# Keys, values and the weighted value of a time-mixing stage read from PSUM by VectorE

### Which function is being tuned?

```python
xk = x * time_mix_k + shifted * (1.0 - time_mix_k)      # likewise xv, xr; x is layer-normed first
k, v = einsum('bsd,ed->bse', xk, Wk), einsum('bsd,ed->bse', xv, Wv)
r = sigmoid(einsum('bsd,ed->bse', xr, Wr))
def step(carry, kv):                                    # scanned over the 512 positions
    aa, bb, pp = carry
    kk, vv = kv
    ww = u + kk
    p = maximum(pp, ww)
    e1, e2 = exp(pp - p), exp(ww - p)
    out = (e1 * aa + e2 * vv) / (e1 * bb + e2)
    ww2 = w + pp
    p2 = maximum(ww2, kk)
    e1b, e2b = exp(ww2 - p2), exp(kk - p2)
    return (e1b * aa + e2b * vv, e1b * bb + e2b, p2), out
x = x + einsum('bsd,ed->bse', r * wkv, Wo)
```

### What was edited?

Key and value stay in the PSUM banks that TensorE writes (banks 2 and 3, or 7 and 4, by the batch's parity) and VectorE reads them there; the receptance has bank 6, the product of weight and value is written to bank 5. ScalarE's two copies are gone. The matmuls run in the order key, receptance, value, with waits of their own: the key's for the differences of the batch two before, the receptance's for the tanh, the value's for the last product with the earlier value. All rounds are written out, for all engines.

```diff
@@ -835,6 +835,11 @@
     front_inverses(pool, m, f.ahead)
+def rwkv_banks(b):
+    n = b[1] % 2
+    return 2 + 5 * n, 3 + n
+
+
 def rwkv_tensor(pe, nc, m, s, f, stage):
     pe.wait_ge(f.weights_mixed, 6)
@@ -842,13 +847,16 @@
         if new:
             h = new[1] % 2
             after_it, before = m.xt[:, h, 1:S + 1], m.xt[:, h, 0:S]
+            k_bank, v_bank = rwkv_banks(new)
             transpose_batch(pe, nc, m, s, new, stage)
             xt_ready(pe, s, new, stage)
-            if new[1]:
-                pe.wait_ge(f.k_kept, count(new, 1, 0))
             if late:
-                pe.wait_ge(f.vr_kept, count(late, 2, 2))
-            for n, bank in enumerate((2, 3 + h, 5 + h)):
+                pe.wait_ge(f.less, count(late, 2, 2))
+            for n, bank in ((0, k_bank), (2, 6), (1, v_bank)):
+                if n == 2 and now:
+                    pe.wait_ge(f.r_kept, count(now, 1, 1))
+                if n == 1 and late:
+                    pe.wait_ge(f.terms, count(late, 1, 1))
                 pe.matmul(m.bank[bank][:, :], f.w_now[:, n, :], after_it, start=True, stop=False)
                 pe.matmul(m.bank[bank][:, :], f.w_before[:, n, :], before, start=False, stop=True).then_inc(f.kvr, 1)
         if late:
@@ -858,7 +866,7 @@
                 last = pe.matmul(m.bank[1][:, t * P:(t + 1) * P], f.rw[:, t * P:(t + 1) * P], f.wo[:, :], start=True, stop=True)
             last.then_inc(f.out, 1)
-    rounds(pe, body, 4)
+    rounds_unrolled(body, 4)
 def rwkv_scalar(act, nc, m, s, f, stage):
@@ -871,9 +879,8 @@
             h = now[1] % 2
             if done:
                 act.wait_ge(f.mixed, count(done, 1, 1))
-            act.wait_ge(f.kvr, count(now, 3, 3))
-            act.activation(f.vr[:, h, 0, :], m.bank[3 + h][:, :], ACT.Copy).then_inc(f.vr_kept, 1)
-            act.activation(f.vr[:, h, 1, :], m.bank[5 + h][:, :], ACT.Tanh, scale=0.5).then_inc(f.vr_kept, 1)
+            act.wait_ge(f.kvr, count(now, 3, 2))
+            act.activation(f.tanh_r[:, h, :], m.bank[6][:, :], ACT.Tanh, scale=0.5).then_inc(f.r_kept, 1)
         if late:
             act.wait_ge(f.below, count(late, 1, 1))
             act.activation(f.log[:, :], f.den[:, :], ACT.Ln).then_inc(f.logs, 1)
@@ -884,13 +891,8 @@
             act.wait_ge(f.less_pool, count(now, 2, 2))
             act.activation(f.e[:, h, 0, :], f.d[:, 0, :], ACT.Exp, bias=f.decay[:, 1:2]).then_inc(f.exps, 1)
             act.activation(f.e[:, h, 1:4, :], f.d[:, 1:4, :], ACT.Exp).then_inc(f.exps, 1)
-        if new:
-            if late:
-                act.wait_ge(f.less, count(late, 2, 2))
-            act.wait_ge(f.kvr, count(new, 3, 1))
-            act.activation(f.k[:, new[1] % 2, :], m.bank[2][:, :], ACT.Copy).then_inc(f.k_kept, 1)
-
-    rounds(act, body, 4)
+
+    rounds_unrolled(body, 4)
 def rwkv_vector(dve, nc, m, s, f, stage):
@@ -898,27 +900,31 @@
     steps = Steps(dve, f.steps, 3)
     ahead = Steps(dve, f.ahead_steps, 3)
     u = f.first[:, :]
+    ev = m.bank[5][:, :]
     def body(new, now, late, done):
         if late:
             h = late[1] % 2
-            v, tanh_r = f.vr[:, h, 0, :], f.vr[:, h, 1, :]
+            v, tanh_r = m.bank[rwkv_banks(late)[1]][:, :], f.tanh_r[:, h, :]
             steps.begin(late)
             dve.wait_ge(f.exps, count(late, 2, 2))
             dve.tensor_tensor_scan(f.sum_w[:, h, 1:S + 1], f.e[:, h, 0, :], f.e[:, h, 1, :], 0.0, ALU.mult, ALU.add).then_inc(f.sums, 1)
-            steps.mark(dve.tensor_tensor(f.ev[:, :], f.e[:, h, 1, :], v, ALU.mult))
+            dve.wait_ge(f.kvr, count(late, 3, 3))
+            steps.mark(dve.tensor_tensor(ev, f.e[:, h, 1, :], v, ALU.mult))
         if now:
             n = now[1] % 2
-            k, old, largest = f.k[:, n, :], f.largest[:, n, 0:S], f.largest[:, n, 1:S + 1]
-            dve.wait_ge(f.k_kept, count(now, 1, 1))
+            k, old, largest = m.bank[rwkv_banks(now)[0]][:, :], f.largest[:, n, 0:S], f.largest[:, n, 1:S + 1]
+            dve.wait_ge(f.kvr, count(now, 3, 1))
             dve.tensor_tensor_scan(largest, f.decay[:, 1:2].to_broadcast([P, S]), k, -BIG, ALU.add, ALU.max).then_inc(f.maxima, 1)
         if late:
             steps.need()
-            dve.tensor_tensor_scan(f.sum_wv[:, h, 1:S + 1], f.e[:, h, 0, :], f.ev[:, :], 0.0, ALU.mult, ALU.add).then_inc(f.sums, 1)
+            dve.tensor_tensor_scan(f.sum_wv[:, h, 1:S + 1], f.e[:, h, 0, :], ev, 0.0, ALU.mult, ALU.add).then_inc(f.sums, 1)
         if now:
             dve.wait_ge(f.maxima, count(now, 1, 1))
             dve.scalar_tensor_tensor(f.top[:, :], k, u, old, ALU.add, ALU.max).then_inc(f.tops, 1)
+            if late:
+                dve.wait_ge(f.exps, count(late, 2, 2))
             dve.tensor_tensor(f.d[:, 1, :], k, largest, ALU.subtract).then_inc(f.less, 1)
             dve.wait_ge(f.tops, count(now, 1, 1))
             dve.scalar_tensor_tensor(f.d[:, 3, :], k, u, f.top[:, :], ALU.add, ALU.subtract).then_inc(f.less, 1)
@@ -945,7 +951,7 @@
             dve.wait_ge(f.inverses, count(late, 1, 1))
             dve.scalar_tensor_tensor(f.rw[:, :], f.num[:, :], 0.5, f.inverse[:, :], ALU.mult, ALU.mult).then_inc(f.mixed, 1)
-    rounds(dve, body, 4)
+    rounds_unrolled(body, 4)
 def rwkv_pool(pool, nc, m, s, f, stage):
@@ -968,7 +974,7 @@
         if ahead and ahead[1]:
             normalise(pool, nc, m, s, ahead, stage)
-    rounds(pool, body, 4)
+    rounds_unrolled(body, 4)
@@ -1935,12 +1941,12 @@
         sem("rwkv_" + n) for n in "less less_pool exps below logs inverses steps".split())
     f.maxima, f.tops, f.sums, f.scaled, f.decay_exp, f.mixes, f.prepared = (
         sem("rwkv_" + n) for n in "maxima tops sums scaled decay_exp mixes prepared".split())
-    f.terms, f.ahead_steps, f.k_kept, f.vr_kept = (sem("rwkv_" + n) for n in "terms ahead_steps k_kept vr_kept".split())
+    f.terms, f.ahead_steps, f.r_kept = (sem("rwkv_" + n) for n in "terms ahead_steps r_kept".split())
     f.w_now, f.w_before, f.wo = sb("w_now", [P, 3, P]), sb("w_before", [P, 3, P]), sb("wo", [P, P])
     f.mix, f.unmix, f.decay, f.first = sb("mix", [P, 3]), sb("unmix", [P, 3]), sb("decay", [P, 2]), sb("first", [P, 1])
-    f.k, f.vr = tmp("rwkv_k", [P, 2, S]), tmp("rwkv_vr", [P, 2, 2, S])
+    f.tanh_r = tmp("rwkv_tanh_r", [P, 2, S])
     f.largest, f.sum_w, f.sum_wv = (tmp(n, [P, 2, S + 1]) for n in ("largest", "sum_w", "sum_wv"))
-    f.top, f.ev, f.num, f.den, f.log, f.inverse, f.rw = (tmp("rwkv_" + n, [P, S]) for n in "top ev num den log inverse rw".split())
+    f.top, f.num, f.den, f.log, f.inverse, f.rw = (tmp("rwkv_" + n, [P, S]) for n in "top num den log inverse rw".split())
     f.d, f.e, f.ew = tmp("less", [P, 4, S]), tmp("exps", [P, 2, 4, S]), tmp("rwkv_ew", [P, 2, S])
     loads += [(f.w_now[:, :, :], a["wkvr"]), (f.wo[:, :], a["wo"]), (f.mix[:, :], a["mix"]), (f.decay[:, 0:1], a["decay"]),
               (f.first[:, :], a["first"])]
```

### Where does the old version spend its time?

The page is one execution under the profiler, slowest core; times in us unless marked ns, Lnnn a source line. Parts: engine busy times, 40 slices in busy tenths (PEclk is TensorE's granted clock), DMA queues, the critical chain, the costliest instruction groups (busy, mean ns, idle before and its releaser), DMA issues. The chain is left out here.

```text
span 2157.5 us, 28456 instructions
## 1 busy us (share of the span) xinstructions
PE 1647.5 (76%) x8402; PEld 972.8 (45%) x8402; DVE 1663.4 (77%) x3350; ACT 1058.8 (49%) x2010; POOL 1095.8 (51%) x874
## 2 busy tenths in 40 slices
PE   5636957999999995965556975888898798884792
PEld 2315951323333334954345942344344344343691
DVE  6986568888888854556885667999999989998564
ACT  4442660766666783637743633453453453431461
POOL 5634761112222014752227774666666666675776
PEclk8765986999999996977867987898798898896896
DMA  8803233333333301231013620000000000000363
GB/s 249 124 0 54 78 90 51 45 47 46 41 42 42 40 2 44 79 109 26 0 41 95 173 82 6 0 1 1 1 0 0 0 0 0 0 0 19 116 168 103
DMA packets 150618, 108.69 MB, mean 50 GB/s; under 512 B 16744, under 2 KB 141936, under 8 KB 150352
## 3 DMA queue, kind: packets, MB, share of 16 engines
q1 hardware_dynamic: 137296, 80.00, 18.4%
q0 software_dynamic: 13184, 27.06, 4.1%
HBM read 42.97 MB, written 44.38 MB: 40 GB/s over the span
## 5 line engine op out<-in xcount | busy, mean ns | idle before, releaser
L1849 POOL TENSOR_TENSOR m_hc<-m_state,bc 128x512 f32<-128x512 f32 x256 | 377.8, 1476 | 223.4 <-DVE m_state L1783 223.4
L1207 DVE TENSOR_REDUCE maxima<-banks 128x1 f32<-128x512 f32 x512 | 320.5, 682 | 34.5 <-PE banks L1044 33.3
L1706 ACT ACTIVATE banks<-banks,rates 128x512 f32<-128x512 f32 x256 | 168.7, 661 | 340.2 <-PE banks L1544 339.6
L1160 ACT ACTIVATE h_p<-banks 128x512 f32<-128x512 f32 x512 | 274.7, 597 | 114.0 <-PE banks L1052 112.2
L1783 DVE TENSOR_TENSOR_SCAN m_state<-banks,m_drive 128x512 f32<-128x512 f32 x256 | 311.4, 1217 | 24.0 <-ACT banks L1706 21.3
L432 ACT ACTIVATE hid<-banks,slot 128x128 f32<-128x128 f32 x708 | 211.0, 366 | 142.8 <-PE banks L351 142.2
L351 PE MATMUL banks<-xt,slot 128*128 128x128 f32 x1416 | 217.9, 291 | 24.2 <-issue 20.2
L1044 PE MATMUL banks<-ks,qs 128*128 128x512 bf16 x512 | 205.4, 404 | 40.0 <-DMA qs<-nothing 22.7
L621 DVE TENSOR_TENSOR ys<-banks,slot 128x128 f32<-128x128 f32 x262 | 76.4, 292 | 170.7 <-PE banks L359 165.0
L359 PE MATMUL banks<-slot,hid 128*128 128x128 f32 x1416 | 207.7, 283 | 0.0
L351 PEld LDWEIGHTS banks<-xt,slot 128*128 128x128 f32 x1416 | 190.5, 203 | 32.3 <-issue 28.0
(11 more groups left out here) (629 smaller groups left out, 3217.6 us busy)
## 6 DMA issues: line engine op xcount, KB each, us to landing
xg<-sorted_x SPq DMA_DIRECT2D x38, 256.0 KB
sorted_y<-ys SPq DMA_DIRECT2D x38, 256.0 KB
qs<-part SPq DMA_DIRECT2D x144, 64.0 KB
ks<-part SPq DMA_DIRECT2D x144, 64.0 KB
sorted_x<-zeros SPq DMA_DIRECT2D x3, 1984.0 KB, 15.6
xg<-rows SPq DMA_DIRECT2D x20, 258.0 KB
t1w<-in_t1w SPq DMA_DIRECT2D x16, 256.0 KB, 5.8
yg<-home SPq DMA_DIRECT2D x16, 256.0 KB
```

What stands on the lines that cost most here:

```text
L1160: act.activation(f.p[:, slot % 2, j, :], m.bank[5 + item % SHIFTED_BANKS][:, :], ACT.Exp, scale=1.0 / math.sqrt(HD)).then_inc(f.exps, 1)
L1207: dve.reduce_max(f.maxima[:, tile, head:head + 1], m.bank[bank][:, :], AX_X).then_inc(f.ring_read, 1)
L1706: act.activation(m.bank[2 + n % 2][:, :], m.bank[2 + n % 2][:, :], ACT.Exp, scale=f.rates[:, col:col + 1]).then_inc(f.decays, 1)
L1849: pool.tensor_tensor(f.hc[:, n % 8, :], f.state[:, n % 4, :], f.bc[:, now[1] % 2, 1, :], ALU.mult).then_inc(f.weighed, 1)
```

### How fast was the old version?

| what | value |
|---|---|
| time, median of three runs | 2154.91 us (2153.94 to 2157.74) |
| span of the profiled execution; its own time lies in the range above | 2157.5 us |
| VectorE busy, whole span | 1663.4 us (77%) |
| VectorE busy from 80 to 140 us | 19.55, 19.48 and 19.48 of each 20 us |
| GpSimd busy, same three stretches | 13.83, 12.83 and 10.27 us |
| a steady round, first scan to first scan (L909) | 95.91 to 113.08 us |
| L924, L921: three-operand operations on keys, VectorE | 1746 and 1479 ns each |
| L944, L946: the same form, late in the round | 690 and 692 ns each |
| L885, L886: exponentials, ScalarE | 708 and 1467 ns each |
| L875, L891: copies of value and key, ScalarE | 591 and 577 ns each |
| L1849: GpSimd's product in the state-space stage | 1476 ns, 256 times, 377.8 us |

### What was expected?

VectorE was taken to bound the stage: 4.4 us less in each of seven full rounds (31 us), some 3 us in the first and last, minus 2 us, about 32 us less, giving 2,123 us, range 2,115 to 2,137.

### Did it help?

The edit saved 1.3% of the run time.

| | before | changed |
|---|---|---|
| median of the runs, us | 2156.18 (2153.94 to 2157.74, 4 runs) | 2130.18 (2123.83 to 2130.92, 4 runs) |
| ratio, 95% interval | 1 | 0.987 (0.9852 to 0.9888) |
| span of the profiled execution, us | 2157.5 | 2121.8 |
| last addition to x of the first stage begins at, us | 156.97 | 122.79 |

The kernel is 1.3% faster. The first stage is 34.2 us shorter (156.97 - 122.79), and the traced executions keep that to the end: the span is 35.7 us shorter. But the traced execution of the changed kernel was the shortest of its four, and that of the kernel before the longest of its four.

The account below looks back on a forecast made before the run.

Parts of the forecast that it names:

- VectorE's path: Steady round of the first stage: value product, maximum scan and operations on keys get shorter with PSUM operands, 4.7 us less.
- The tail: From the denominator's end to the next round's first scan: stays, as ScalarE needs 4.6 us there.
- Collision of the normalisation with the first scan: Start of each round: GpSimd's normalisation will now collide with the first scan, operands still in SBUF, costing 0.3 us.
- Copies and new waits: ScalarE's copies, off the path, bring nothing themselves; TensorE's new waits end about a round before their results are needed.
- The rival: First stage: PSUM operands don't shield VectorE, single banks add some 1 us waiting per round; 2,163 us; chance of slower 0.03.
- the last one, from the stage to the whole: From the first stage's gain to the whole kernel: 2 us taken off for disturbed starts and the drain, leaving about 32 us.

### Why was the prediction right, and where its size was off?

The forecast was 2,123 us, 32 us less than 2154.91; measured were 2130.18 us, 26.0 us below the kernel before in the same series (ratio 0.987, 0.9852 to 0.9888), and in two further series 28.4 and 30.1 us less.

**Main cause.** VectorE and GpSimd got in each other's way. In the kernel before, a VectorE operation that took both operands from SBUF while a GpSimd product or difference was reading SBUF was held up until that was through, and GpSimd's next one until VectorE's was: 1.67 us for each pair in a steady round, with three such operations on keys in a row. Where VectorE was first, as with the scan of the weighted value, it took its usual 1.20 us and GpSimd was the one held up. With GpSimd's products and differences replaced by writes of constants, and keys and weighted value left in SBUF, the operations on keys fell to 0.68 to 0.74 us, the first stage became 29.6 us shorter and the kernel took 2131.43 us (0.988 of the time before): most of the gain without any operand in PSUM. With one operand in PSUM each of them takes 0.68 to 0.74 us beside a GpSimd that reads; the steady rounds went from 17.17 and 16.75 us to 12.49 and 12.35 us, and the first stage became 34.2 us shorter.

**VectorE's path: right.** Forecast from start to start were 0.6, 1.15 and 2.45 us for the value product, the maximum scan and the stretch of operations on keys; the trace has 0.58, 1.12 and 2.49 us. That is 4.7 us less than in the round the forecast was read from, as forecast, but that round was the longer of two kinds that alternate; on the other kind the path became 4.4 us shorter. The lengths were taken from the state-space stage, where VectorE reads PSUM beside a busy GpSimd, and they carried over.

**The tail: right.** From the denominator to the next scan were to stay 4.6 us; it is 4.63 us, and VectorE waits 0.42 us for the exponentials, where it waited 0.39 us.

**Collision of the normalisation with the first scan: mis-sized.** The forecast let GpSimd's normalisation run into the round's first scan from now on, for 0.3 us more per round. The scan takes 1.81 us, where it took 1.93 and 1.85 us (mean of all eight 1520 ns, before 1542). It was held up before already: beside no normalisation it took 1.23 us in the kernel before. So the forecast of 4.4 us less per round came out by some luck. The seven rounds became 31.7 us shorter, 4.5 us each and 31 us forecast, because two errors nearly cancel: the 0.3 us that were wrongly taken off, and some 0.2 us that the choice of the longer round had added.

**Copies and new waits: right for the steady rounds.** ScalarE's copies were said to bring nothing. With two copies put back on ScalarE the kernel took 2126.56 us and the same 12.35 us per round; the first stage alone became 1.2 us longer, in its first rounds. None of TensorE's new waits turns up among what VectorE waited for in the steady rounds.

**The rival: refuted.** It had VectorE held up with PSUM operands too, and some 1 us of waiting for the single banks in each round (2,163 us). With one operand in PSUM no operation is held up, and no round became longer.

**The step that was off: the last one, from the stage to the whole.** For the stage the sum was 34 us (31 for seven rounds and 3 for the first and last), and 34.1 to 34.3 us were measured there in three traces (31.7 and 2.5 in the first of them). I took 2 us off for disturbed starts and the drain; by the medians 4 to 8 us of the 34 are missing. They aren't missing in the traced executions, whose spans are 35.3 to 35.7 us shorter; but each of these was the shortest of its series, and that of the kernel before the longest of its four. If the first stage is as steady in the other executions, the loss lies behind it; that is argued, not shown. The stretch behind it differs between executions in any case: from the last addition's start to the end it took 1997.7 to 2005.0 us in the fourteen traces of this study, whose code there is the same. With the rounds written out and nothing else changed, the first stage ended 0.4 us earlier than in the kernel before and the median was 1.8 us longer. In each of the thirteen series of altered kernels the medians gain less than the first stage does, by 0.2 to 8.2 us. So a part of the loss may come with writing the rounds out and not with PSUM; but all these differences go back to one trace of the kernel before, and the cause stays open.

### What carries over to other kernels?

Where VectorE and GpSimd work side by side, look for the same instruction at two lengths, and at whether its neighbour on the other engine is long too; if one ends a fixed time after the other, they take turns (here 0.55 and 1.12 us). Then leave one of VectorE's operands in the PSUM bank where TensorE wrote it, rather than have another engine copy it to SBUF. The collision moves on to the next instruction with two operands in SBUF, so count all of them: with value and weighted value back in SBUF it was the denominator that grew, from 0.68 to 1.75 us.

### What did the runs show of the hardware that wasn't expected?

- The hold-up is mutual: GpSimd's difference fell from 1774 to 1037 ns and its product from 1660 to 1174 ns without any edit to them, and GpSimd had 14.4 us less busy time in all.
- A GpSimd instruction that only writes isn't held up: constants were written in 0.52 to 0.53 us each, beside VectorE scans and products with both operands in SBUF that were already running. VectorE's operations beside them were not longer either (a scan 1.19 us, a three-operand operation 0.72 us), but no write that started first overlapped them for as much as 0.1 us.
- Not every GpSimd instruction that reads SBUF holds VectorE up. The normalisation's small power operation (128x4) runs for 1.42 us in the kernel before; a VectorE product with both operands in SBUF that starts within it takes 0.69 us, as it does with GpSimd idle:

```profile
111.41 1.42 POOL L173 TENSOR_TENSOR rstd<-mean_var,minus_half 128x4 f32<-128x4 f32 x1 [4.71 <-DVE mean_var L165]
112.00 0.69 DVE L946 SCALAR_TENSOR_TENSOR rwkv_rw<-rwkv_num,rwkv_inverse 128x512 f32<-128x512 f32 x1
```

- The maximum scan counts as having two operands although one of them is a single column read over and over: it took 2.28 us with keys in SBUF behind a reading GpSimd, and 1.21 us with keys in PSUM or with GpSimd's reads replaced by writes.
- Moving one addition from VectorE to GpSimd made another VectorE addition longer, to 1.67 us, so that the steady rounds took 12.37 and 12.73 us, no less than without the move.
